# One program block for attention, experts and combination in a float32 transformer layer

**Profiler page.** One profiled execution on the slowest core, in us unless ns is written; L12 is line 12 of the kernel. 1 busy time (PEld: TensorE's weight loads), 2 busy tenths in 40 slices (PEclk: granted clock), 3 DMA queues, 4 the chain that ended last, 5 costly groups with the idle time before them and its releaser, 6 DMA issues. The chain is left out here.

```text
span 2323.0 us, 37451 instructions
## 1 busy us (share of the span) xinstructions
PE 2180.0 (94%) x12572; PEld 1538.1 (66%) x12572; DVE 1474.7 (63%) x2790; ACT 1244.0 (54%) x2341; POOL 1106.5 (48%) x489
## 2 busy tenths in 40 slices
PE   5999999996999999999999999999968999999969
PEld 4787777775555555555555545555447999999857
DVE  4333333335777666676666666765348999999934
ACT  3222221221256565555656556566648999999812
POOL 2211111111157586686848758589714445445400
PEclk9999999997699999999999999999989999999979
DMA  7322333232401102101120110000066444444478
GB/s 217 105 95 92 104 105 105 84 116 65 86 20 38 38 20 55 34 19 38 29 60 20 38 36 22 11 8 9 11 226 176 79 79 76 80 79 74 72 204 258
DMA packets 117630, 178.91 MB, mean 77 GB/s; under 512 B 22880, under 2 KB 47456, under 8 KB 117120
## 3 DMA queue, kind: packets, MB, share of 16 engines
q1 hardware_dynamic: 94448, 130.61, 19.7%
q0 software_dynamic: 18448, 38.24, 9.3%
q10 hardware_dynamic: 4608, 8.39, 0.9%
HBM read 104.95 MB, written 71.70 MB: 76 GB/s over the span
## 5 line engine op out<-in xcount | busy, mean ns | idle before, releaser
L1134 POOL TENSOR_TENSOR prob_sum<-prob_sum,probs 128x2048 f32<-128x2048 f32 x144 | 660.9, 4590 | 338.3 <-ACT probs L1179 326.7
L1179 ACT ACTIVATE probs<-p_sc 128x512 f32<-128x512 f32 (+3 forms) x1184 | 565.9, 531 | 462.1 <-PE p_sc L1321 246.9
L1213 DVE TENSOR_REDUCE chunk_max<-p_prep 128x1 f32<-128x1024 f32 x256 | 304.7, 1216 | 86.0 <-PE p_prep L1298 85.6
L1216 DVE CUSTOM_DVE_ANT_0 masked_scores<-p_prep,masked_tail 128x640 f32<-128x640 f32 (+3 forms) x256 | 253.3, 1019 | 103.8 <-PE p_prep L1298 103.5
L1336 PE MATMUL p_o<-probs,v_all 128*32 128x512 f32 (+3 forms) x2368 | 278.4, 542 | 0.4 <-ACT probs L1179 0.4
L1469 POOL DMA_INDIRECT y_scratch<-ye,slot_token_and_weight x71 | 138.2, 1946 | 239.5 <-ACT ye L1537 239.5
L1554 DVE TENSOR_TENSOR gu_lr<-w_gu,gu_hr 128x704 fp32r<-128x704 f32 x284 | 239.7, 885 | 12.2 <-ACT gu_hr L1502 7.2
L1321 PE MATMUL p_sc<-q_rest,k_early 98*128 98x512 f32 (+3 forms) x608 | 224.8, 403 | 0.0
L1321 PE MATMUL p_sc<-q_rest,k_other 98*128 98x512 f32 (+3 forms) x608 | 220.8, 404 | 1.6 <-ACT probs L1179 0.9
L1298 PE MATMUL p_prep<-k_early,q_rest 96*128 96x512 f32 (+2 forms) x608 | 195.2, 406 | 20.7 <-DVE chunk_max L1213 11.1
L1502 ACT ACTIVATE gu_hr<-w_gu 128x704 fp32r x284 | 208.2, 784 | 7.7 <-issue 3.4
(11 more groups left out here) (214 smaller groups left out, 4322.4 us busy)
## 6 DMA issues: line engine op xcount, KB each, us to landing
q_rest<-q_columns_scratch SPq DMA_DIRECT2D x84, 256.0 KB, 4.6
xs<-in_L_attn_x SPq DMA_DIRECT2D x8, 1024.0 KB, 7.9
xn_scratch<-xn SPq DMA_DIRECT2D x8, 1024.0 KB, 5.5
q_columns_scratch<-qT_h SPq DMA_DIRECT2D x32, 256.0 KB, 2.0
q_columns_scratch<-qT_l SPq DMA_DIRECT2D x32, 256.0 KB, 2.0
xr<-in_L_attn_x SPq DMA_DIRECT2D x32, 256.0 KB, 2.9
y_scratch<-y_sb SPq DMA_DIRECT2D x32, 256.0 KB, 2.0
attention_scratch<-o_sb SPq DMA_DIRECT2D x32, 256.0 KB, 4.9
```

Source lines behind the costliest of these rows:

```text
L1134: pool.tensor_tensor(prob_sum[:, b % 2], prob_sum[:, b % 2], probs_of(g), ALU.add).then_inc(added, 1)
L1179: act.activation(probs_of(g)[:, h_, q0:QB], p_sc[:, n % SC_BANKS, q0:QB], ACT.Exp, scale=SCALE).then_inc(exp_done, 1)
L1213: dve.tensor_reduce(chunk_max[:, b % 2, at:at + 1], bank, AX.X, ALU.max).then_inc(x_read, 1)
L1216: dve.tensor_tensor_reduce(out=masked_scores[:, n % 2, 0:cols], in0=bank[:, 0:cols], in1=mask[:, 2 * QB - cols:2 * QB], scale=1.0, scalar= ...
```

**Starting point.**

- time, median of 3: 2323.5 us (2323.24 to 2328.13)
- the profiled execution, its own time: 2324.7 us
- its span in the profile: 2323.0 us
- mean granted TensorE clock: 0.972
- busy, of the span: TensorE 2180.0 (94%), VectorE 1474.7 (63%), ScalarE 1244.0 (54%), GpSimd 1106.5 (48%)

**Reference program.**

```python
x = L0_attn_x                                   # (2, 2048, 512), float32
xn = _layernorm(x, axis=-1)
# attention
scores = jnp.einsum('bqkgd,bskd->bkgqs', Qg, K) / scale
attn = jax.nn.softmax(jnp.where(causal, -jnp.inf, scores), axis=-1)
out = jnp.einsum('bkgqs,bskd->bqkgd', attn, V).reshape(Bx, Tx, C) @ Wo + bo
# experts
topk_w, topk_idx = jax.lax.top_k(jax.nn.softmax(x @ gate_w), K)      # K = 2 of E = 8
g = silu(einsum('td,edh->teh', x, w_gate)) * einsum('td,edh->teh', x, w_up)
routed = jnp.einsum('teh,ehd,te->td', g, w_down, comb)
shared = silu(x @ sw_gate) * (x @ sw_up) @ sw_down
x = x + attention(xn) + routed + shared
```

**Modification.**

- Stages 2, 3 and 4 become one block of the program: each engine runs its attention, then its experts, then its combination, with semaphores alone between them.
- The buffers of stage 3 are laid so that the splits `gu_h`, `gu_l` and expert 0's weights lie over the keys and queries that the last two groups of heads no longer read. Expert 0 is loaded when the last four blocks of attention begin; expert 1 after TensorE's last sum; experts 2 to 7 behind it.
- The table of slots is read and the tiles 0 and 1 are gathered in the last unit of attention; the transposes of tile 0 go ahead of the last sum of attention.
- ScalarE waits for the stores of the attention output before it splits tile 0's `w_down`.
- Wo is loaded behind the experts' weights and split in the last tile of the experts. The first four tiles of attention output (`at`) are loaded when the last gate and up product is done; `y_in` only when all results of the experts are stored. TensorE writes the combination in turn into 6 banks instead of 2.
- At the start of attention the rows of ones of `k_early` and `k_other` are set by GpSimd, the first of them in stage 1; eight more pieces of the search for maxima go ahead of the first scores. The boundary between stages 1 and 2 stays.

```diff
                 for i in range(BATCHES):
+                    if i == 2:
+                        pool.wait_ge(xr_ready, TB * i)
+                        pool.memset(k_early[KROWS:QROWS].bitcast(F32), 1.0).then_inc(k_early_ones, 1)
+                        pool.wait_ge(k_early_ones, 1)
...
+            layer.close()
+            passing.close()
...
             ATOMS = [a for b in range(len(BLOCKS)) for a in pieces_of(b)]
-            FIRST = len(pieces_of(0))
+            FIRST = len(pieces_of(0)) + 8
...
+                        if b == LAST_UNIT:
+                            sp.wait_ge(sc_done, HG * block_start(b))
+                            load_expert(sp, 0)
+                sp.wait_ge(x_made, TURN[("sums", len(BLOCKS) - 1)] + 1)
+                load_expert(sp, 1)
                 store_o(len(BLOCKS) - 2)
                 store_o(len(BLOCKS) - 1)
-                for s in o_stored:
-                    sp.wait_ge(s, 16 * len(BLOCKS) // 2)
...
+                pool.wait_ge(mask_set, 2)
+                pool.memset(k_other[KROWS:QROWS].bitcast(F32), 1.0).then_inc(k_ones_set, 1)
+                pool.wait_ge(k_ones_set, 1)
...
                                                 choice[:, c, t, :], None).then_inc(scattered, 16)
-                pool.wait_ge(scattered, 16 * len(scatters))
-                pool.dma_start(slot[:].rearrange("p t o -> p (t o)"), slot_d.rearrange("(p t) o -> p (t o)", p=P)
-                               ).then_inc(slots_loaded, 16)
-                pool.wait_ge(slots_loaded, 16)
+                    if g == block_start(LAST_UNIT) + 2:
+                        pool.wait_ge(scattered, 16 * len(scatters))
+                        pool.dma_start(slot[:].rearrange("p t o -> p (t o)"),
+                                       slot_d.rearrange("(p t) o -> p (t o)", p=P)).then_inc(slots_loaded, 16)
+                    if g == block_start(LAST_UNIT) + 6:
+                        pool.wait_ge(slots_loaded, 16)
+                        gather(pool, 0)
+                        gather(pool, 1)
                 weigh_out(len(BLOCKS) - 1)
...
-                dve.memset(k_early[KROWS:QROWS].bitcast(F32), 1.0).then_inc(ones_set, 1)
-                dve.memset(k_other[KROWS:QROWS].bitcast(F32), 1.0).then_inc(ones_set, 1)
                 dve.memset(ones[:], 1.0).then_inc(ones_set, 1)
                 dve.wait_ge(mask_set, 2)
...
                         elif what == "sums":
+                            if a == len(BLOCKS) - 1:
+                                xT_lo(dve, 0)
                             invert(a)
...
-                pe.wait_ge(ones_set, 3)
+                pe.wait_ge(k_early_ones, 1)
                             weigh(a)
                         else:
+                            if a == len(BLOCKS) - 1:
+                                transpose_x(pe, 0, 0)
                             sums(a)
 
...
             gu_h, gu_l = sb("gu_hr", [P, DK, 2, H], F32R), sb("gu_lr", [P, DK, 2, H], F32R)
+            W_GU = DK * 2 * H
+            weights = sb("weights", [P, E, W_GU + HC * D])
+            act_g = sb("act_gr", [P, H])
             dn_h, dn_l = sb("dn_hr", [P, HC, D], F32R), sb("dn_lr", [P, HC, D], F32R)
+            ye = sb("ye", [P, 2, D])
+            hT_h, hT_l = sb("hT_hr", [P, HC, P], F32R), sb("hT_lr", [P, HC, P], F32R)
+            h = sb("h_r", [P, HC * P])
+            wo = sb("wo", [P, GROUPS, D])
             xg = sb("xg", [P, 2, D])
+            layer.close()
+            w_gu = weights[:, :, 0:W_GU].rearrange("p e (k b n) -> p e k b n", k=DK, b=2)
+            w_dn = weights[:, :, W_GU:].rearrange("p e (c n) -> p e c n", c=HC)
...
+            def load_expert(sp, e):
+
+                landed = w_loaded[e % 2]
+                if e > 1:
+                    sp.wait_ge(landed, 16 * W_DMAS * (e // 2) + e % 2)
+                sp.dma_start(w_gu[:, e, :, 0, :], w_gate[e].rearrange("(k p) n -> p k n", p=P)
+                             ).then_inc(landed, 16)
+                sp.dma_start(w_gu[:, e, :, 1, :], w_up[e].rearrange("(k p) n -> p k n", p=P)
+                             ).then_inc(landed, 16)
+                sp.dma_start(w_dn[:, e, 0:HC - 1, :], w_down[e, 0:(HC - 1) * P, :].rearrange(
+                    "(k p) n -> p k n", p=P)).then_inc(landed, 16)
...
+            def gather(pool, t):
+
+                wait(pool, xT_done, t - 1)
+                pool.indirect_dma_start(xg[:, t % 2], None, xn_d, bass.IndirectOffsetOnAxis(slot[:, t, 0:1], 0)
+                                        ).then_inc(gathered[t % 2], 16)
+
+            def xT_lo(dve, t):
+
+                dve.wait_ge(xTh_done, t + 1)
+                dve.tensor_tensor(xT_l[:], p_x[:], xT_h[:], ALU.subtract).then_inc(xTl_done, 1)
+
+            def transpose_x(pe, t, k):
+
+                pe.wait_ge(gathered[k], 16 * (t // 2 + 1))
+                wait(pe, xTl_done, t)
+                for c in range(DK):
+                    ins = pe.transpose(p_x[:, c, :], xg[:, k, c * P:(c + 1) * P], ident[:])
+                ins.then_inc(xT_done, 1)
+
+            def experts_sync(sp):
+                for e in range(2, E):
+                    load_expert(sp, e)
+                for g in range(GROUPS):
+                    sp.dma_start(wo[:, g, :], Wo[g * P:(g + 1) * P, :]).then_inc(wo_loaded, 16)
+
+            def experts_gpsimd(pool):
                 pool.memset(h[:, H:HC * P], 0.0).then_inc(padded, 1)
-                def gather(t):
-
-                    wait(pool, xT_done, t - 1)
-                    pool.indirect_dma_start(xg[:, t % 2], None, xn_d, bass.IndirectOffsetOnAxis(slot[:, t, 0:1], 0)
-                                            ).then_inc(gathered[t % 2], 16)
 
                 def give(t):
 
@@ -1469,17 +1500,13 @@
                     pool.indirect_dma_start(y_d, bass.IndirectOffsetOnAxis(slot[:, t, 0:1], 0), ye[:, t % 2], None,
                                             compute_op=ALU.add).then_inc(y_stored, 16)
 
-                gather(0)
-                gather(1)
-                gather(2)
+                gather(pool, 2)
                 for t in range(SLOT_TILES):
                     if t + 3 < SLOT_TILES:
-                        gather(t + 3)
+                        gather(pool, t + 3)
                     give(t)
-                pool.wait_ge(y_stored, 16 * SLOT_TILES)
...
                 act.sem_inc(w_loaded[1], 1)
 
                 def xT_hi(t):
@@ -1505,6 +1532,9 @@
                 def weights_dn(t):
                     e = expert(act, t, passed_act)
                     wait(act, y_done, t)
+                    if isinstance(t, int) and t == 0:
+                        for s in o_stored:
+                            act.wait_ge(s, 16 * len(BLOCKS) // 2)
...
+                    if here and not after:
+                        wo_upper(act, 0)
+                        wo_upper(act, 1)
                     if after:
                         xT_hi(t + 1)
                         weights_gu(t + 1, e, REST)
                     if here:
                         weights_dn(t)
+                    if before and not here:
+                        wo_upper(act, 2)
+                        wo_upper(act, 3)
+                        upper(act, 0)
                     if before:
                         act.wait_ge(y_done, t)
...
+                        wo_lower(dve, 0)
+                        wo_lower(dve, 1)
...
+            y_in = sb("y_in", [P, IN_RING, D])
+            acc = sb("acc", [P, IN_RING, D])
+            sb("pad_to_rows", [P, (W_GU + HC * D) * E + 2 * W_GU + H + 2 * HC * D + 2 * D + 2 * HC * P + HC * P
+                               + GROUPS * D - 2 * GROUPS * D - 2 * GROUPS * 2 * P - 2 * IN_RING * D])
+            at = sb("at", [P, IN_RING, GROUPS, P])
+            banks = [pb(f"p_a{n}", [P, D]) for n in range(8)]
+            p_a = banks[5:] + banks[:3]
+            layer.close()
...
+
+            def wo_upper(act, g):
+                act.wait_ge(wo_loaded, 16 * GROUPS)
+                act.activation(wo_h[:, g, :], wo[:, g, :], ACT.Copy).then_inc(wo_hi, 1)
+
+            def wo_lower(dve, g):
+                dve.wait_ge(wo_hi, g + 1)
+                dve.tensor_tensor(wo_l[:, g, :], wo[:, g, :], wo_h[:, g, :], ALU.subtract).then_inc(wo_lo, 1)
+
+            def upper(act, t):
+                act.wait_ge(at_loaded[t % IN_RING], 16 * (t // IN_RING + 1))
+                wait(act, a_done, t - 1)
+                if t == 0:
+                    act.wait_ge(dn_lo, HC * SLOT_TILES)
+                act.activation(at_h[:, t % 2], at[:, t % IN_RING], ACT.Copy).then_inc(at_hi, 1)
+
+            def load_at(sp, t):
+                sp.dma_start(at[:, t % IN_RING], at_d[t // KT * GROUPS:(t // KT + 1) * GROUPS, :,
+                                                      t % KT * P:(t % KT + 1) * P].rearrange("g p q -> p g q")
+                             ).then_inc(at_loaded[t % IN_RING], 16)
+
+            def combine_sync(sp):
+                for s in o_stored:
```

(113 more changed lines are left out.)

101 lines of the change are left out of this document (35 added, 66 removed).

**Outcome.** The edit saved 1.7% of the run time.

The changed kernel took 2285.98 us, median of 4 (2284.61 to 2286.55), against 2323.4 us for the kernel before on the same chip: 37.4 us less, a ratio of 0.9833 with a 95% interval of 0.9816 to 0.985. Its profiled execution took 2284.61 us with a span of 2282.8 us, and its mean granted clock was 0.984 (before: 0.972).

What follows compares the result with a forecast made beforehand. TensorE was taken to bound all four stages, the gain being its idle time at three boundaries: 7 + 16 + 14 = 37 us, 2323.5 - 37 = 2286.5 us, range 2276 to 2297 us.

Steps and rivals of the forecast that it cites:

- Attention's start: Start of attention: TensorE's wait of 8.27 us shortens and its 8.51 us wait for the maxima gets work; 7 us together.
- The memsets: Start of attention: VectorE's memsets, from 556.63 to 560.75, leave the path to TensorE's release; about 4 us gained.
- the worth of the eight pieces: Start of attention: eight pieces fill the 8.51 us wait, keeping VectorE busy a little beyond the maxima's arrival; 3 us gained.
- Attention to experts: Between attention and the experts' first product: TensorE's gap of 21.3 us shrinks; gain 16 us.
- tile 0 is there already, only the inversion and a split lie between: Attention to experts: with tile 0 gathered and transposed, inverting the sums and one chunk's split remain, an estimated 3 us.
- ScalarE's new wait for the last stores: Attention to experts: these stores queue behind expert 1's load, and the wait may give back about 2 us.
- the sentence on how the time might end slower: Expert 1's load holds ScalarE over 20 us; moved pieces and gathers delay attention's last unit as much: 2329 us; slower 0.02.
- Experts to combination: From TensorE's stop at 2210.27 into the combination, which began at 2229.77 before: gain 14 us with some low clock.
- tiles 0 and 1 follow at once: Start of the combination: TensorE runs two tiles without waiting, then stops until about 2222.
- the six banks bring little: Combination: the six banks that TensorE writes in turn add little; no separate size given.

**Why the prediction was right in its time and wrong in two of its terms.**

The forecast was 2286.5 us and the time 2285.98. That closeness is partly luck: one term was much too small, and a loss that the sum left out nearly cancelled it.

**Main cause.** The change took TensorE's idle time out of three boundaries. By the traces the end of the first attention block came 13.5 us sooner after stage 1, the experts' first product 17.2 us sooner after attention's last sum, and the end 15.2 us sooner after the experts' last product: 45.9 us, of which attention's last unit gave 6.3 back. Three small differences (-1.4, +3.0, -1.0) make up the rest of the 40.2 us between the two spans.

**Attention's start: predicted 7 us, measured 13.5.** The memsets were rightly sized: about 4 us forecast, and TensorE's wait fell from 8.27 to 3.87. The step that failed is the worth of the eight pieces (of the search for maxima) moved ahead of the first scores: 3 us forecast, 9.3 measured when they were taken out again (the kernel then took 2298.0 us, against 2288.5 for a kernel with them and with two banks instead of six). The forecast looked only at the wait that they fill, 8.51 us, and took off what the pieces would run over; that part held, as the first scores came 18.5 us after attention's first product and 17.2 before, 1.3 us later. It did not price what the pieces cost where they stood. In the kernel before, the eight pieces of block 1 that follow the first scores kept VectorE from 581.44 to 590.7 us, 9.2 us, with TensorE alternating with it and granted 0.50 of its clock. The first and the last of them:

```profile
581.44 0.82 DVE L1216 CUSTOM_DVE_ANT_0 masked_scores<-p_prep,masked_tail 128x640 f32<-128x640 f32 x1 [9.71 <-PE p_prep L1298]
...
589.50 1.22 DVE L1216 CUSTOM_DVE_ANT_0 masked_scores<-p_prep,masked_tail 128x1024 f32<-128x1024 f32 x1
```

That would make a piece moved from there worth its whole turn; the numbers fit, but no run parts this from the clock. The stretches of the kernel before (the third figure from the end is the granted clock):

```profile
585.00:590.00 5.00, 4.19 (x11) 2.58 (x11) 4.33 (x9) 0.49 (x1) 0.00 (x0) 0.50 1.06 217
600.00:605.00 5.00, 5.00 (x20) 3.19 (x20) 3.58 (x12) 0.79 (x3) 0.00 (x0) 0.50 0.02 4
615.00:620.00 5.00, 5.00 (x19) 2.88 (x18) 3.75 (x7) 2.19 (x4) 0.00 (x0) 0.50 0.19 40
620.00:625.00 5.00, 5.00 (x20) 2.42 (x23) 3.63 (x6) 1.99 (x4) 0.00 (x0) 0.58 0.02 3
625.00:630.00 5.00, 3.82 (x40) 1.99 (x32) 2.94 (x5) 1.79 (x3) 1.94 (x1) 1.00 0.00 0
```

and of the changed kernel:

```profile
585.00:590.00 5.00, 4.75 (x20) 2.52 (x19) 2.10 (x5) 1.58 (x4) 0.00 (x0) 0.62 1.07 217
590.00:595.00 5.00, 4.21 (x22) 2.58 (x23) 4.83 (x10) 1.21 (x4) 0.00 (x0) 1.00 1.09 226
600.00:605.00 5.00, 3.46 (x10) 2.09 (x11) 2.79 (x4) 1.20 (x2) 0.00 (x0) 0.74 0.43 88
605.00:610.00 5.00, 5.00 (x19) 3.43 (x19) 3.48 (x10) 2.90 (x5) 0.00 (x0) 0.50 0.00 0
610.00:615.00 5.00, 5.00 (x43) 1.53 (x43) 1.57 (x3) 0.68 (x2) 0.00 (x0) 0.73 0.02 3
615.00:620.00 5.00, 3.84 (x20) 1.99 (x20) 4.41 (x9) 2.39 (x4) 4.00 (x1) 1.00 0.00 2
```

TensorE was busy nearly all the time before and still had 0.50, which is its 1.2 GHz level, until about 624 us; with the pieces moved it had the 2.4 GHz level from about 589 us, lost it at about 602 and had it again from about 613. Whether the clock is a cause here or goes along with the moved work is not settled. One pair of traces says what it may be worth. With the two early gathers put back behind attention the program is the same up to this point, but the clock was at the lower level from 598.6 to 612.2 us instead of from 602.4 to 612.7, and block 0 ended 62.4 us after stage 1 instead of 61.0: 1.3 us for 3.4 us more of low clock. Without the eight pieces it was low for 23.9 us more than with them (64.9 against 41.0), which at that rate, an estimate, is 9 us, as much as the turns of the pieces. So the clock may be the way in which the whole gain comes about. Sixteen matmuls whose result nobody reads, put into the wait for the maxima without the pieces, raised it only for a moment, and block 0 ended no sooner (70.3 us after stage 1, as without them). So filling the wait so, without moving work, is shown to gain nothing.

**Attention to experts: predicted 16 us, measured 17.2, and two parts of it were tried alone.** The step "tile 0 is there already, only the inversion and a split lie between" held: 4.1 us against an estimated 3. With the gathers of tiles 0 and 1 and the transposes of tile 0 put back behind attention, still in one program block, the gap was 15.1 us; with expert 0's load alone put back it was 11.0. The meeting of the engines was thus a part only, and joining the blocks without the early transfers would have left most of the gap. The forecast loss of 2 us by ScalarE's new wait for the last stores did not come: it split `w_down` at 1699.37, right behind its gate and up weights.

**What the sum left out: 6.3 us in attention's last unit.** I had named the gathers' hold on that unit only in the sentence on how the time might end slower, and had put nothing of it into the sum. The kernel before, TensorE's wait for GpSimd's last addition in block 28:

```profile
1629.01 1.07 PE L1356 MATMUL p_prep<-prob_sum,ones_v 128*32 128x512 f32 x8 [2.96 <-POOL prob_sum L1134]
```

and the changed kernel, GpSimd in that block, TensorE's wait, and three stretches of busy time and clock:

```profile
1575.01 0.60 POOL L1174 DMA_DIRECT2D slot_token_and_weight<-slot_scratch  x1
...
1576.88 18.80 POOL L1150 TENSOR_TENSOR prob_sum<-prob_sum,probs 128x2048 f32<-128x2048 f32 x4
1595.84 1.01 POOL L1471 DMA_INDIRECT xg<-xn_scratch,slot_token_and_weight  x1 [0.16 <-POOL prob_sum L1150]
1597.15 0.97 POOL L1471 DMA_INDIRECT xg<-xn_scratch,slot_token_and_weight  x1 [0.31 <-issue]
...
1616.90 1.93 PE L1377 MATMUL p_prep<-prob_sum,ones_v 128*32 128x512 f32 x8 [5.38 <-POOL prob_sum L1150]
...
1610.00:1615.00 5.00, 1.52 (x28) 0.65 (x20) 0.00 (x0) 0.00 (x0) 4.86 (x2) 1.00 0.00 0
1615.00:1620.00 5.00, 3.10 (x11) 1.24 (x12) 1.03 (x3) 0.40 (x1) 1.85 (x1) 0.62 0.00 0
1620.00:1625.00 5.00, 5.00 (x22) 2.18 (x25) 2.06 (x4) 3.00 (x7) 4.58 (x2) 0.70 0.01 3
```

In that block GpSimd does almost nothing but additions, of about 4.7 us each, and TensorE already waited for the last of them, 2.96 us. The slot table and two gathers take 0.60, 1.01 and 0.97 us of GpSimd; the wait grew by 2.42 us to 5.38, and from the longer stop on the clock was 0.62 and 0.70 in two stretches of 5 us, where it had stayed at 1.00. Block 28 took 54.2 us instead of 50.5, 2.4 of it the longer wait. With the gathers out of it, it took 51.1 (gathers behind attention) and 51.3 (gathers two blocks later). The Trainium skill's page "Advanced Engine Details and Errata", section Clock Domains, says that the TensorE array's clock is gated to 1.2 GHz when it is idle. The trace agrees here, 0.62 and 0.70 at a stop of 5.38 us and behind it; at attention's start it does not, 0.50 in stretches in which TensorE was busy 5.00 of 5 us, and there the measurement decides.

Block 29 grew from 34.5 to 36.3 us, and that is the tail of the same low clock, which reached 4.1 us into it. The block in the kernel before and in the changed one:

```profile
1630.14:1664.60 34.46, 34.19 (x235) 17.70 (x236) 14.97 (x49) 23.03 (x49) 28.69 (x7) 1.00 0.03 10
1618.90:1655.25 36.35, 36.08 (x235) 18.49 (x236) 15.08 (x49) 23.15 (x49) 28.74 (x7) 0.94 0.03 9
```

In all nine traces its length goes with its granted clock: 34.5 us at 1.00, 35.0 twice at 0.98, 36.2 to 36.4 five times at 0.94 or 0.95, and 37.5 at 0.91. What brings the low clock is less clear than that it costs: it came in every trace but that of the kernel before, also with the gathers moved away, where the wait was 3.02 us and not 5.38. Block 31 grew by the remaining 0.7 us, from 7.4 to 8.1, and took 7.4 again when tile 0's gather, transposes and lower half were put back behind attention.

**Experts to combination: predicted 14 us, measured 15.2.** Every step held: tiles 0 and 1 follow at once, then TensorE stops because VectorE adds tile 0 before it makes tile 2's lower half. The restart was forecast 12 us after the experts' last product and came 10.8 after it (2196.09 - 2185.3). That the six banks bring little was right: with two banks the time from the experts' last product to the end was 97.4 us against 97.5. With tiles 1 to 4 split ahead of the first addition, and three more tiles of attention output loaded ahead of `y_in`, it was 94.3, so that order cost 3.2 us.

**Small differences of 1.5 us.** Blocks 10 and 22 took 42.8 and 41.7 us before and 41.3 and 40.1 after, by no work that differs. In the seven variants block 10 took 42.7 or 42.8 us four times and 41.3 three times, and block 22 took 41.7 or 41.8 five times and 40.1 or 40.2 twice. It is TensorE's clock: the mean granted over the block was 0.96 each time that it took longer and 1.00 each time that it did not. This accounts for the 3.0 us of blocks 1 to 27, and it is no effect of the change, since programs that are the same in these blocks show both.

**What to carry to other kernels.**

Joining program blocks pays by what can be started early, not by the meeting that it saves: list every transfer and split that the first product of the next stage needs, and see that all of them are under way, since here either of two left late reopened 7 to 11 of 17 us. Then look at the engine that is to issue them early: if it already releases the bottleneck there, each of its instructions is paid for, and a stop may be paid twice, by itself and by the lower clock behind it. Price work that is moved into idle time by its turn where it stood, and not only by the wait that it fills: here the turns, at the clock granted there, came to 9.2 us and the gain was 9.3, whether it came by the work itself or by the clock that rose with it. And before two traces are compared in total, compare stretch by stretch with the granted clock beside it: 1.5 us in one block came from the clock alone.

**What the runs showed of the hardware.**

- TensorE's clock stayed at 0.50 from 580 to 620 us in the kernel before although it was busy 4.2 to 5.0 of every 5 us. In the changed kernel, with eight pieces moved ahead of the first scores, it rose at 589 us, fell again at 602 and rose at 613.
- A small stop can have a long tail: after a wait of 1.76 us for maxima, in a stretch of 4 us in which TensorE was busy 2.24, the next 4 us were granted 0.50 and the 4 after them 0.65. It need not: block 10 has a stop of 1.3 us in the kernel before (at 940.8 us) and in the changed one (at 928.8), and the clock fell behind it in the first, where the block took 1.5 us longer, and not in the second.
- With two gathers of 256 KB issued at 1667.77 and 1669.09 us beside eight transfers of 2 KB, the last of them issued by 1669.94, TensorE waited for the small ones until 1672.88, in a block where it had not waited before. That the gathers held them up is likely, and was not tried by itself.
